# Second mixture of experts: gate logits of the first eight dense units from fp32 activations

**Trace summary.** How to read it: one execution, slowest core, us unless ns; L and a number is a source line. 1 busy time by engine, 2 the same in 40 slices (tenths; PEclk the granted TensorE clock), 3 DMA queues, 4 the chain that set the end, 5 groups by cost and what they waited for, 6 DMA issues and landing times. The chain is left out here.

```text
span 1830.4 us, 37160 instructions
## 1 busy us (share of the span) xinstructions
PE 1507.4 (82%) x14066; PEld 786.8 (43%) x14138; DVE 1341.5 (73%) x2672; ACT 820.7 (45%) x1278; POOL 449.4 (25%) x469
## 2 busy tenths in 40 slices
PE   5769999999999579999999755887787856799993
PEld 3522222222222136666676644222222223577993
DVE  6736778776887678888888566999999956554432
ACT  2466666666666244444444263000001057656541
POOL 2340000000000015555555620000000122243565
PEclk9989999999999889999999966999999977899996
DMA  8543433343343470000000056322222000455795
GB/s 287 230 163 86 120 101 109 104 122 106 105 111 86 133 277 1 2 2 2 2 2 2 4 196 231 109 84 84 94 84 83 13 13 11 137 182 169 248 300 161
DMA packets 130164, 199.35 MB, mean 109 GB/s; under 512 B 35824, under 2 KB 83760, under 8 KB 128464
## 3 DMA queue, kind: packets, MB, share of 16 engines
q1 hardware_dynamic: 106928, 179.02, 29.8%
q10 hardware_dynamic: 18976, 9.70, 1.8%
q0 software_dynamic: 4096, 8.40, 1.6%
HBM read 109.50 MB, written 57.41 MB: 91 GB/s over the span
## 5 line engine op out<-in xcount | busy, mean ns | idle before, releaser
L655 ACT ACTIVATE arena<-ps 128x1024 f32<-128x1024 f32 x256 | 248.3, 1022 | 187.7 <-PE ps L582 187.7
L1236 DVE SCALAR_TENSOR_TENSOR arena<-arena,masks 128x1024 f32<-128x1024 f32 x256 | 320.4, 1321 | 6.2 <-PEq L1189 5.3
L1206 PE MATMUL ps<-arena 128*32 128x512 f32 x2048 | 244.7, 623 | 70.9 <-DVE arena L1236 70.9
L674 DVE TENSOR_SCALAR arena<-arena 128x1024 f32<-128x1024 f32 x256 | 170.4, 676 | 93.2 <-ACT arena L655 92.2
L1497 ACT ACTIVATE arena<-ps 128x512 f16<-128x512 f32 x256 | 152.2, 595 | 172.1 <-PE ps L1427 170.4
L1463 PEld LDWEIGHTS ps<-arena 128*128 128x128 f16 x3072 | 191.1, 98 | 60.0 <-DVE arena L1602 5.0
L1427 PE MATMUL ps<-arena 128*128 128x512 f16 x768 | 208.4, 382 | 6.4 <-DVE arena L1602 6.2
L1602 DVE SCALAR_TENSOR_TENSOR arena<-ps,arena 128x512 f16<-128x512 f32 x256 | 172.5, 685 | 55.4 <-ACT arena L1497 54.6
L1463 PE MATMUL ps<-arena 128*128 128x128 f16 x3072 | 210.9, 219 | 1.4 <-DVE arena L1602 0.7
L1715 POOL TENSOR_TENSOR arena<-arena 128x512 f32<-128x512 f32 (+2 forms) x192 | 157.2, 819 | 158.4 <-DVE arena L1661 147.7
L1206 PEld LDWEIGHTS ps<-arena 128*32 128x32 f32 x2048 | 62.5, 114 | 246.9 <-issue 127.2
(11 more groups left out here) (229 smaller groups left out, 2164.9 us busy)
## 6 DMA issues: line engine op xcount, KB each, us to landing
arena<-rec_rows SPq DMA_DIRECT2D x256, 128.0 KB, 2.7
arena<-arena SPq DMA_DIRECT2D x92, 320.0 KB
arena<-gat_rows SPq DMA_DIRECT2D x8, 2048.0 KB, 7.7
qk_parts<-arena SPq DMA_DIRECT2D x8, 1024.0 KB, 4.4
arena<-qk_parts SPq DMA_DIRECT2D x32, 256.0 KB, 2.8
gat_values<-arena SPq DMA_DIRECT2D x16, 512.0 KB, 2.7
arena<-gat_values SPq DMA_DIRECT2D x16, 512.0 KB, 8.5
sorted_x<-arena SPq DMA_DIRECT2D x12, 512.0 KB
```

The source lines that it names most:

```text
L655: nc.scalar.activation(weights(c, n), k.bank2(BANKS[2 * (n % 2)]), ACT.Exp, scale=SCALE).then_inc(exp_done, 1)
L674: nc.vector.tensor_scalar(p, p, E_LO, E_HI, ALU.max, ALU.min).then_inc(clip_done, 1)
L1206: last = nc.tensor.matmul(k.ps[h * HS:(h + 1) * HS, 4 * u + bank + half, :], w[:, u, c * P + h * HS:c * P + (h + 1) * HS], halves(pm[:, 4 ...
L1236: nc.vector.scalar_tensor_tensor(out=pm[:, 4 * (c % 2) + h, :], in0=rows[:, u, h, :], scalar=small[:, u, c * H + h:c * H + h + 1], in1=edg ...
```

**Starting point.**

| what | value |
|---|---|
| median of three runs | 1829.26 us (1828.68 to 1829.94) |
| the profiled execution: its time, its span | 1832.44 us, 1830.4 us |
| mean granted TensorE clock | 0.931 of full speed |
| busy in the span: TensorE, VectorE, ScalarE, GpSimd | 82%, 73%, 45%, 25% |
| Gelu of the dense units (L2120) | first at 1491.5 us, last at 1704.7 us, 128 of them |
| gate logits (L2016) | first at 1501.7 us, last at 1707.3 us, 768 of them |

**Reference program.**

```python
x = x + _L1_ffn_ref(_layernorm(x, axis=-1), W1, b1, Wg, bg, Wd, bd)   # x: 8 x 1024 x 128

def _L1_ffn_ref(x, W1, b1, Wg, bg, Wd, bd):            # C = 128, HID = 512, E = 8
    xf = x.reshape(-1, 128)
    H = jax.nn.gelu(xf @ W1 + b1, approximate=False)
    probs = jax.nn.softmax(H @ Wg + bg, axis=-1)       # the gate
    assign = jnp.argmax(probs, axis=-1)
    for e in range(8):
        y = H @ Wd[e] + bd[e]
        out = out + jnp.where((assign == e)[:, None], probs[:, e:e + 1] * y, 0.0)
```

**Modification.** In units 0 to 7, Gelu writes one fp32 result into the memory that held the two fp16 halves; there is no low half, and the logits are 16 products of fp32 by fp32 a unit instead of 48 of fp16 by fp16. The gate weights in fp32 are not scaled by 64, so the first four gates use a scale of 1. Units 8 to 15 stay as they were; `gelus` counts the Gelus for the waits.

```diff
+    HALVES_FROM = 2 * SEG_UNITS
...
+    h_whole = h.rearrange("p u v j t -> p (u v j t)").bitcast(F32).rearrange("p (u j t) -> p u j t", u=2, j=K)
...
+    def gelus(c):
+
+        return c + max(0, c - K * HALVES_FROM)
...  hidden (TensorE)
-                    pe.wait_ge(gelu_done, 2 * (c - 1))
+                    pe.wait_ge(gelu_done, gelus(c - 1))
...  logits (TensorE)
-                pe.wait_ge(hlo_done, K * (m + 1))
+                if m < HALVES_FROM:
+                    pe.wait_ge(gelu_done, gelus(K * (m + 1)))
+                else:
+                    pe.wait_ge(hlo_done, K * (m + 1 - HALVES_FROM))
...
+                        if m < HALVES_FROM:
+                            last = nc.tensor.matmul(k.ps[:, L_BANK, at_col:at_col + E], h_whole[:, m % 2, j, i * P:(i + 1) * P],
+                                                    ex.wg[:, j, :], start=(j == 0), stop=(j == K - 1))
+                            continue
...  gelu (ScalarE)
-                if c >= 2:
-                    act.wait_ge(hlo_done, c - 1)
+                if m < HALVES_FROM:
+                    nc.scalar.activation(h_whole[:, m % 2, j, :], k.ps[:, H_BANKS[c % 2], :], ACT.Gelu,
+                                         scale=1.0 / WS).then_inc(gelu_done, 1)
+                    return
+                if c >= K * HALVES_FROM + 2:
+                    act.wait_ge(hlo_done, c - K * HALVES_FROM - 1)
...  h_low (VectorE)
-                dve.wait_ge(gelu_done, 2 * (c + 1))
+                if m < HALVES_FROM:
+                    return
+                dve.wait_ge(gelu_done, gelus(c + 1))
...  gate (VectorE)
-                s.did(stt(out=lg, in0=ps_l, scalar=1.0 / WS, in1=lane(ex.bg), op0=ALU.mult, op1=ALU.add))
+                s.did(stt(out=lg, in0=ps_l, scalar=1.0 if 2 * g < HALVES_FROM else 1.0 / WS, in1=lane(ex.bg),
+                          op0=ALU.mult, op1=ALU.add))
```

**Predicted.** No single engine bounds units 0 to 7, a ring of ScalarE, VectorE and TensorE; the first sorted tile's start, waiting for the first scatter, sets the end. Gain 6.5 + 1.3 - 1.3 = 6.5 us: 1822.8 us, 8 in 10 between 1818 and 1827.5.

**After the run.** New time over old: 1.0063, so slower.

The changed kernel took 1841.74 us (median of four runs, 1837.97 to 1844.03) against 1829.11 us before: a ratio of 1.0063, with a 95% interval of 1.0048 to 1.0078. It is slower, by about 9 to 14 us. The profiled execution took 1837.97 us, with a span of 1836.1 us, and is the fastest of the four.

What follows compares the result with a forecast made beforehand.

Steps and rivals of the forecast that it cites:

- the start of the first sorted tile sets the end: Units 0 to 7: no single engine limits; the first sorted tile's start counts, so earlier routing of units 0 to 3 shortens the kernel.
- A relief of 6.5 us from the Gelus that go: ScalarE, 1500 us to first scatter: about 18 second Gelus at 0.54 us, 9.7 us, two thirds counted as gain.
- 1.3 us from the subtractions in front of the routing: VectorE, before the routing: free of a subtraction it awaited, it starts the routing about 1.3 us sooner.
- two thirds of the second Gelus: ScalarE before the scatter: 6.5 of 9.7 us counted, some Gelus being hidden behind TensorE, table loads and the gate's steps.
- the fp32 products cost half a us more a unit: TensorE gate logits: 16 fp32 products take roughly 2 us against 1.46, perhaps 1.3 us more over three logits on the path.
- The other yardstick: TensorE gate logits: four fp32 products with 128 columns took 1.06 us, used beside four with 8 columns in 0.56.
- the 26.3 us between the first scatter and the first sorted tile stay as they are: First scatter (1545.79) to first sorted tile (1572.14): 26.3 us untouched, the tile waiting for sorted rows, not dense work.
- The way to a loss that the forecast named: TensorE, lower clock: fp32 products 0.26 us each, 11 us over four units against the gain, 1833 us; slower by over 0.2%: 0.10.

**Why the prediction was wrong.**

The forecast was 6.5 us faster, 1822.8 us; the kernel became 12.6 us slower, 1841.74.

**The main cause.** The gate logits from fp32 activations cost TensorE far more than the 48 fp16 products that they replace: 3.6 us a unit at the full granted clock and 6.8 at the lower one, against 1.34 to 1.47. With the relief of ScalarE and VectorE alone, and the fp16 products kept, the kernel took 0.990 of the time before; with the fp32 products alone 1.012; with both, which is the change, 1.006. Both the price and the relief were real, and the price outweighed the relief.

**That the start of the first sorted tile sets the end: held.** In six traces of five kernels the first sorted tile started 69.3 to 101.1 us after the layer's first transpose, and from there to the end it took 255.7 to 261.8 us. Most of what differs was decided at that tile.

**A relief of 6.5 us from the Gelus that go, and 1.3 us from the subtractions in front of the routing: too small.** With the relief alone the first scatter came 14.0 us sooner, not 7.8. The forecast counted two thirds of the second Gelus, but a unit lost more than its Gelus: from one unit's first product to the next it took 6.5, 6.0 and 5.7 us for the third to fifth unit, where the kernel before needed 11.5, 8.4 and 8.3. TensorE's granted clock was higher as well: from the layer's start to the first scatter it was 0.77 in the mean with the relief alone and 0.68 before. Five stretches with the relief alone (stretch, its length, busy us and records, clock, DMA share, GB/s):

```profile
1504.00:1514.00 10.00, 8.48 (x71) 0.50 0.00 0
1514.00:1524.00 10.00, 8.48 (x129) 0.91 0.01 2
1524.00:1534.00 10.00, 7.48 (x90) 1.00 0.01 2
1534.00:1544.00 10.00, 7.73 (x101) 0.83 0.11 35
1544.00:1554.00 10.00, 7.43 (x105) 1.00 0.16 54
```

How much of the 14.0 us is the clock and how much are waits that engines no longer pass on to each other was not separated.

**That the fp32 products cost half a us more a unit, 1.3 us over three units' logits: the step that failed.** The four logits before the routing took 6.84, 3.63, 4.31 and 4.27 us in the changed kernel and 1.46, 1.35, 1.34 and 1.34 with the relief alone: 13.6 us more. The first scatter came 13.4 us later than with the relief alone (58.0 against 44.6), so nearly all of the 14.0 was given back. That the two agree so well is partly luck: the first unit's logits took 5.4 us more and the second's started only 1.7 later for it, while from the start of the fourth unit's logits to the scatter it took 4.7 us more, of which these logits are 2.9. The forecast had read a row of the trace before (L2033), four fp32 matmul records with 8 columns in 0.56 us, as four products. The line of code behind it is a loop of two: a fp32 product is two records, each with its own weight load. Even read as four products the row gave 2.2 us for 16, 0.8 more a unit and not 0.5; that was rounded down, and of the four logits ahead of the routing it took three. The page before the change had the count, too: the expert output products stand there with 736 records, for 92 sorted tiles of four products each, that is 368. The page's row, and eight of these records in the chain of waits before the change, at the full clock:

```profile
L2058 PE MATMUL ps<-arena 128*128 128x128 f32 x736 | 105.6, 288 | 0.8 <-DVE arena L2325 0.5
...
1581.58 0.95 PE ps L2058 x8
```

Read so, 16 products are 32 records, and at 0.12 us a record, though these have 128 columns and not 8, a unit is 3.8 us, where 3.63 was measured. The other yardstick, four transposes in 1.06 us, didn't help: a transpose is one record.

The Trainium skill says in "FP8 and Floating Point Precision", TensorE Precision Notes, that a true fp32 matmul goes through the array in four passes, and in "TensorE: Matmul & The Clock Gate", LDWEIGHTS (loading the stationary operand), that loading weights takes the number of columns divided by 1.2, in ns. An estimate from these two, 16 products of four passes of 128 columns, is 6.83 us; at the lower clock the trace agrees, with 6.83 and 6.84 us. At the full clock it doesn't: 3.63 us was measured, about half, and the measurement decides.

**That the 26.3 us between the first scatter and the first sorted tile stay as they are, and the tile waits for the scattered rows and not for dense work: fell as well.** It was 33.9 us. While GpSimd scatters, the logits of units 4 to 6, with other dense products, must pass TensorE ahead of the first tile, and these logits took 6.84 + 6.83 + 4.36 = 18.0 us; before the change they took 1.47 + 1.47 + 1.35 = 4.3. From scatter to tile TensorE was busy 14.31 of 26.35 us before, and 31.39 of 33.92 in the changed kernel (stretch, its length, busy us and records, clock, DMA share, GB/s):

```profile
1545.79:1572.14 26.35, 14.31 (x188) 0.74 0.19 61
...
1544.06:1577.98 33.92, 31.39 (x146) 0.60 0.33 113
```

The wait for the rows, 3.14 us before, was used up, and TensorE came later still. With the relief alone (7.11 us of waiting) and with the change in units 0 to 3 alone (3.29 us) the tile still waited for the rows. That units 4 to 7 make the net loss is shown by the change in units 0 to 3 alone: 1.001 of the time before (0.9991 to 1.0032), with the tile at 84.4 us (84.9 before).

**The way to a loss that the forecast named, 4.2 us a unit at the lower granted clock and 1833 us in all: the right danger, still too cheap.** It was 6.8 us at the lower clock, because of the same count. At the full clock throughout, the logits of units 4 to 6 would have taken some 10.9 us (3 x 3.63, an estimate) instead of 18.0; no run held the clock, so its share in the loss is not shown.

What stays open: the traces account for 7 us up to the first sorted tile, and the timed runs for 9 to 14. A part is the choice of executions: the two traces are of 1832.44 and 1837.97 us, 5.5 apart, while the medians are 12.6 apart. In a second trace of the changed kernel the part after that tile took 3.7 us longer than in the first; no run isolated why.

**What to carry to other kernels.**

Before a row of the trace is used as the price of an operation, divide its count by the number of times that the code issues it: here fp32 products had two records each, and transposes of fp32 data one. When many small fp32 products share TensorE with a ring of other engines, price them by their records and not by their columns (at the full clock a record took 0.12 us with 128 columns and 0.11 with 8), at the lower granted clock as well as at the full. And test the two halves of such a trade apart: the relief alone was worth more than twice the loss that the whole change showed in the layer's traces (18.2 us against 6.8).

**What the runs showed of the hardware.**

The fp16 products with 8 columns hardly depended on the granted clock (48 of them took 1.46 us at 0.50 and 1.34 at 1.0), while the fp32 ones did (6.84 and 3.63 us for 32 records). The Trainium skill ("TensorE: Matmul & The Clock Gate", Weight-path perf modes) says that the fast weight load is on for 128 weights that are not fp32; the traces fit it, with 25 to 28 ns a product for fp16 and 105 to 207 ns a record for fp32, from the first record to the next instruction.

TensorE was busy all the time in stretches of the changed kernel that were mostly such small fp32 products, and in the first three of these its clock stayed at the lower of its two levels, 1.2 GHz (columns: stretch, its length, busy us and records, clock, DMA share, GB/s):

```profile
1550.00:1555.00 5.00, 5.00 (x25) 0.50 0.16 52
1555.00:1560.00 5.00, 5.00 (x23) 0.50 0.16 52
1560.00:1565.00 5.00, 5.00 (x23) 0.50 0.16 52
1565.00:1570.00 5.00, 5.00 (x33) 0.73 0.54 169
```

It rose to the full 2.4 GHz between 1567 and 1568 us, after products with W1 and transposes since 1562.87, was full until 1571, and fell within the next logits (1568.43 to 1572.64): 0.56 from 1571 to 1572, 0.50 from there to 1577, though TensorE was busy throughout these logits. The products with W1 between the logits paid as well: three took 1.44 us at the lower clock, and 0.81 at the full clock in other units. Whether the change lowered the clock is not shown. From the first scatter to the first tile it was 0.60 in the mean with the change, 0.74 before and 0.85 with the relief alone, but the kernel before, too, had 0.50 from 1550 to 1557 us, with products with W1 at 1.44.
